# CIN tower on one core: shift tiles interleaved field by field over the partitions, squares made in the gather layout

## What was changed

The four groups of a shift tile no longer stand one after another on blocks of 32 partitions; partition 4k + g holds field k of group g. Group g now has the consecutive shifts 4g + 1 to 4g + 4 for a half of the shifts (`SPAN` = 4) instead of every fourth, so the rows that a partition loads follow one another in DRAM. The weights are laid out to match. The squares are made from the gathered tile (128 partitions x 256 columns) by ScalarE, their low part by GpSimd, and twelve small transfers bring the three parts to the 96 partitions of `squares_parts`. Waits change with them. In the first chunk the squares go through four transfers, too, and the addition of the layer-0 weights is one operation instead of three.

```diff
+SPAN = FIELDS // 2 // GROUPS
+SQUARE_MOVES = 3 * GROUPS
...
-        squares = relu1[0:FIELDS, :]
+        squares = cut[RING_CUT - 1][0:FIELDS, 1, :]
+        squares_full = sb("squares_full", [128, PER_GROUP * DIM])
+        squares_high = sb("squares_high", [128, PER_GROUP * DIM], f32r)
+        squares_low = sb("squares_low", [128, PER_GROUP * DIM], f32r)
...
+            def low_squares(c):
+                pool.wait_ge(squares_made, number(c))
+                pool.tensor_tensor(squares_low[:, :], squares_full[:, :], squares_high[:, :].bitcast(f32),
+                                   ALU.subtract).then_inc(squares_low_made, 1)
...
                 low_part(c, ("b", 1))
+                if exists(ahead(c)):
+                    low_squares(ahead(c))
                 low_part(c, ("b", 2))
...
             def load_shifts(c, to, lo, hi, done):
                 x = twice(c)
                 for g in range(GROUPS):
-                    s = GROUPS * lo + g + 1
-                    src = x[s:s + FIELDS, :]
-                    rows = bass.AP(src.tensor, src.offset, [[COLS, FIELDS], [GROUPS * COLS, hi - lo], [1, COLS]])
-                    sp.dma_start(to[g * FIELDS:(g + 1) * FIELDS, :, :], rows).then_inc(done, 16)
+                    src = x[SPAN * g + lo + 1:SPAN * g + lo + 1 + FIELDS, :]
+                    rows = bass.AP(src.tensor, src.offset, [[COLS, FIELDS], [COLS, hi - lo], [1, COLS]])
+                    sp.dma_start(to[g::GROUPS, :, :], rows).then_inc(done, 16)
...
-                    sp.dma_start(x4[g * FIELDS:(g + 1) * FIELDS, :], x[0:FIELDS, :]).then_inc(x4_in, 16)
+                    sp.dma_start(x4[g::GROUPS, :], x[0:FIELDS, :]).then_inc(x4_in, 16)
+
+            def move_squares(c):
+                sp.wait_ge(squares_low_made, number(c))
+                if not is_one(c):
+                    sp.wait_ge(unit_used, count(order, c, "squares", 1))
+                w = PER_GROUP * DIM
+                for n, part in enumerate((squares_high, squares_high, squares_low)):
+                    for g in range(GROUPS):
+                        sp.dma_start(squares_parts[n * FIELDS:(n + 1) * FIELDS, g * w:(g + 1) * w].bitcast(f32),
+                                     part[g * FIELDS:(g + 1) * FIELDS, :].bitcast(f32)).then_inc(squares_in, 16)
...
             def step(c):
                 if exists(ahead(c)):
-                    sp.wait_ge(squares_made, number(c) + 1)
                     wait_stored(ahead(c))
...
-            def low_squares(c):
-                dve.wait_ge(squares_made, number(c))
-                dve.tensor_tensor(squares_parts[2 * FIELDS:, :], squares, squares_parts[0:FIELDS, :].bitcast(f32),
-                                  ALU.subtract).then_inc(squares_low_made, 1)
...
-                pe.wait_ge(squares_low_made, number(c))
+                pe.wait_ge(squares_in, number(c) * (16 * SQUARE_MOVES))
...
             def square(c):
-                act.wait_ge(x4_in, number(c) * (16 * GROUPS))
...
-                act.activation(squares, x4[0:FIELDS, :], ACT.Square)
-                act.activation(squares_parts[0:2 * FIELDS, :], x4[0:2 * FIELDS, :], ACT.Square).then_inc(squares_made, 1)
+                p = c[1]
+                act.wait_ge(gathered[p], (c[0] + 1) * (16 * PER_GROUP))
+                if not is_one(c):
+                    act.wait_ge(squares_in, (number(c) - 1) * (16 * SQUARE_MOVES))
+                act.activation(squares_full[:, :], gath[p][:, :], ACT.Square)
+                act.activation(squares_high[:, :], gath[p][:, :], ACT.Square).then_inc(squares_made, 1)
...
-                act.wait_ge(squares_low_made, number(c) + 2 if exists(ahead(c)) else CHUNKS - 1)
+                if not is_zero(c):
+                    act.wait_ge(summed1, number(c))
                 act.activation(relu1[:, :], acc1[:, :], ACT.Relu, bias=b1_sb[:, 0:1]).then_inc(acc1_free, 1)
...
                 if exists(ahead(c)):
-                    act.wait_ge(summed1, number(c))
                     square(ahead(c))
```

More of the change, by code:

```diff
@@ L123, in dlrm_tower @@
         first_back_in = [sem(f"first_back_in{h}") for h in range(HALVES0)]
-        first_squares_made = sem("first_squares_made")
+        first_squared = sem("first_squared")
+        first_squares_in = sem("first_squares_in")
         first_made = sem("first_made")
@@ L149, in dlrm_tower @@
         squares_low_made = sem("squares_low_made")
+        squares_in = sem("squares_in")
         unit_used = sem("unit_used")
@@ L279, in first_shifts @@
         def first_shifts(g, lo, hi, h):
-            src = twice((0, 0))[GROUPS * lo + g + 1:GROUPS * lo + g + 1 + FIELDS, half(h)]
-            return bass.AP(src.tensor, src.offset, [[COLS, FIELDS], [GROUPS * COLS, hi - lo], [1, HALF]])
+            src = twice((0, 0))[SPAN * g + lo + 1:SPAN * g + lo + 1 + FIELDS, half(h)]
+            return bass.AP(src.tensor, src.offset, [[COLS, FIELDS], [COLS, hi - lo], [1, HALF]])
         block = ctx.enter_context(nc.Block())
@@ L303, in gather @@
                         pool.wait_ge(stored[p], (c[0] + p - 1) * (16 * GROUPS))
+                    if isinstance(c[0], int) and c == (1, 0):
+                        pool.wait_ge(first_squared, 1)
+                    else:
+                        pool.wait_ge(squares_made, number(c) - 2)
                 pool.wait_ge(rows_ready, number(c) + 1)
@@ L324, in _ @@
                 gather((n // 2, n % 2))
+            def low_squares(c):
+                pool.wait_ge(squares_made, number(c))
+                pool.tensor_tensor(squares_low[:, :], squares_full[:, :], squares_high[:, :].bitcast(f32),
+                                   ALU.subtract).then_inc(squares_low_made, 1)
             rows((1, 1))
+            low_squares((0, 1))
             low_part((0, 1), ("l0", 1))
             gather((1, 1))
+            low_squares((1, 0))
             pool.wait_ge(dve_low_made, count(dve_lows, (1, 0), ("l0", 0)))
@@ L386, in _ @@
                 for g in range(GROUPS):
-                    rows = slice(g * FIELDS, (g + 1) * FIELDS)
-                    sp.dma_start(front[0][rows, 0:PAIR, half(h)], first_shifts(g, 0, PAIR, h))\
+                    sp.dma_start(front[0][g::GROUPS, 0:PAIR, half(h)], first_shifts(g, 0, PAIR, h))\
                         .then_inc(first_front0_in[h], 16)
+                if h == 0:
+                    sp.wait_ge(first_squared, 1)
+                    w = PER_GROUP * DIM
+                    for g in range(GROUPS):
+                        sp.dma_start(squares[:, g * w:(g + 1) * w], squares_full[g * FIELDS:(g + 1) * FIELDS, :])\
+                            .then_inc(first_squares_in, 16)
             store((0, 1))
@@ L394, in _ @@
             sp.wait_ge(first_made, first(1, ("l0", 1)))
-            sp.wait_ge(first_squares_made, HALVES0)
             load_x4((0, 1))
@@ L398, in _ @@
                 for g in range(GROUPS):
-                    rows = slice(g * FIELDS, (g + 1) * FIELDS)
-                    sp.dma_start(back[rows, :, half(h)], first_shifts(g, FRONT, SHIFTS, h))\
+                    sp.dma_start(back[g::GROUPS, :, half(h)], first_shifts(g, FRONT, SHIFTS, h))\
                         .then_inc(first_back_in[h], 16)
+            move_squares((0, 1))
             store((1, 0))
@@ L404, in _ @@
             sp.wait_ge(unit_made, count(pairs, (0, 1), ("l0", 1)))
-            sp.wait_ge(squares_made, 1)
             wait_stored((1, 0))
@@ L409, in _ @@
             load_front((1, 0), 1)
+            move_squares((1, 0))
             sp.wait_ge(first_made, len(FIRST))
@@ L423, in step @@
                     load_front(ahead(c), 1)
+                    move_squares(ahead(c))
                 if exists(after(c)):
@@ L524, in _ @@
             dve.wait_ge(w0_in, 48)
[L525 to L528, removed]
+            dve.tensor_tensor(w0_stage, w0_stage, w0_mi_stage, ALU.add).then_inc(w0_ready, 1)
             dve.wait_ge(w_high_ready, 1)
@@ L541, in _ @@
             product((0, 1), ("l0", 1))
-            low_squares((0, 1))
             low_part((0, 1), ("l0", 0))
@@ L547, in _ @@
             product((1, 0), ("l0", 1))
-            low_squares((1, 0))
             low_part((1, 0), ("l0", 0))
@@ L565, in step @@
                     product(ahead(c), ("l0", 1))
-                    low_squares(ahead(c))
                 low_part(c, ("a", 3))
@@ L576, in _ @@
             pe.wait_ge(w1_in, 32)
-            pe.wait_ge(w0_ready, 3)
+            pe.wait_ge(w0_ready, 1)
             def first_use(h, unit):
@@ L590, in first_squares @@
             def first_squares(h):
-                pe.wait_ge(first_squares_made, h + 1)
+                pe.wait_ge(first_squares_in, 16 * GROUPS)
                 pe.matmul(acc0[:, half(h)], w0_sq_sb[:, :], squares[:, half(h)], start=False, stop=False)
@@ L745, in _ @@
             act.activation(w0_sq_parts[2 * FIELDS:, :], w0_sq_sb[:, :], ACT.Copy).then_inc(w_high_ready, 1)
-            act.wait_ge(w0_ready, 3)
+            act.wait_ge(w0_ready, 1)
```

(39 more changed lines are left out.)

## The computation

```python
def _cin_forward(inputs, Ws, bs):            # inputs: (1024, 32, 64)
    x0 = h = inputs
    for i in range(2):
        z = jnp.einsum('bhd,bmd->bhmd', h, x0).reshape(batch, H * M, dim)
        out = jnp.einsum('bcd,oc->bod', z, Ws[i]) + bs[i][None, :, None]
        out = jax.nn.relu(out)
        if i == 0:
            h = out[:, :64, :]
            finals.append(out[:, 64:, :])
        else:
            finals.append(out)
    return jnp.sum(jnp.concatenate(finals, axis=1), axis=-1)
...
h = jnp.concatenate([z, dense_ctx], axis=1)
h = jnp.maximum(h @ W_top1 + b_top1, 0.0)
h = jnp.maximum(h @ W_top2 + b_top2, 0.0)
y = h @ W_top3
```

## The kernel as it stood

| | |
|---|---|
| median of 3 runs | 2034.13 us (2033.67 to 2034.53) |
| the profiled execution, its span | 2033.31 us, 2031.5 us |
| TensorE busy | 2009.6 us (99%) |
| VectorE busy | 1950.3 us (96%) |
| ScalarE busy | 1704.3 us (84%) |
| GpSimd busy | 1671.5 us (82%) |
| mean busy share of the 16 DMA engines, hardware queue | 73.2% |
| one step, from one sum over layer 1 to the next on VectorE | 1000.58 to 1031.12 us, 30.54 us |
| four rounded matmuls, start to the next start | 1000.10 to 1001.01 us, 0.91 us |
| GpSimd's wait for VectorE's layer-0 low part in that step | 2.88 us |
| landing of a 256 KB load of `front`, median | 6.0 us |

### One profiled run, no edit

The page is one execution under the profiler, slowest core; times in us unless marked ns, Lnnn a source line. Parts: engine busy times, 40 slices in busy tenths (PEclk is TensorE's granted clock), DMA queues, the critical chain, the costliest instruction groups (busy, mean ns, idle before and its releaser), DMA issues.

```text
span 2031.5 us, 28187 instructions
## 1 busy us (share of the span) xinstructions
PE 2009.6 (99%) x6984; PEld 1311.1 (65%) x6984; DVE 1950.3 (96%) x977; ACT 1704.3 (84%) x3095; POOL 1671.5 (82%) x828
## 2 busy tenths in 40 slices
PE   7899999999999999999999999999999999999999
PEld 3566666666666666666666666666666666666664
DVE  4899999999999999999999999999999999999991
ACT  4789888888888888888888888888888888888872
POOL 2688988988988988988988988988988988988850
PEclk9999999999999999999999999999999999999999
DMA  8977877877877877777777777777777778778740
GB/s 191 193 162 161 177 167 159 177 168 159 174 167 162 174 165 164 173 164 166 172 166 165 171 165 166 171 166 166 169 167 167 170 166 168 168 165 170 168 93 0
DMA packets 122274, 330.19 MB, mean 163 GB/s; under 512 B 25873, under 2 KB 42417, under 8 KB 122258
## 3 DMA queue, kind: packets, MB, share of 16 engines
q1 hardware_dynamic: 111986, 318.43, 73.2%
q0 software_dynamic: 8192, 8.40, 2.2%
q10 hardware_dynamic: 2080, 3.17, 0.6%
HBM read 313.12 MB, written 16.78 MB: 162 GB/s over the span
## 4 chain that ended last, share of the span: by engine, by line
PE 94%; DMA 2%; ACT 1%; issue 1%; POOL 1%; SPq 1%; DVE 1%; DVEq 0%; ACTq 0%; POOLq 0%
PE acc L597 93%; DMA x_twice<-gath 1%; PE h_a L672 1%; PE acc L672 1%; PE h_b L672 1%; POOL low L319 0%; ACT acc L730 0%; POOL gath L307 0%; DVE whole L478 0%; ACT h_b L711 0%; DMA gath<-in_tables,rows_sb 0%; ACT high L692 0%; SPq L400 0%; ACT h_a L721 0%; SPq L366 0%
## 5 line engine op out<-in xcount | busy, mean ns | idle before, releaser
L319 POOL TENSOR_TENSOR low<-cut,high 128x1024 fp32r<-128x1024 f32 x504 | 1194.0, 2402 | 240.3 <-PE acc L597 98.0
L692 ACT ACTIVATE high<-cut 128x2048 fp32r<-128x2048 f32 x378 | 725.4, 1919 | 148.9 <-DVE cut L478 140.3
L597 PE MATMUL acc<-whole,w_sb 128*128 128x512 f32 x1764 | 797.5, 592 | 0.0
L597 PE MATMUL acc<-high,w_high 128*128 128x512 f32 x1512 | 552.9, 447 | 5.0 <-ACT h_a L721 2.5
L597 PEld LDWEIGHTS acc<-whole,w_sb 128*128 128x128 f32 x1764 | 333.3, 189 | 321.7 <-issue 302.0
L307 POOL DMA_INDIRECT gath<-in_tables,rows_sb x256 | 469.2, 1833 | 69.9 <-issue 62.1
L597 PE MATMUL acc<-high,w_low 128*128 128x512 f32 x1512 | 468.2, 391 | 0.0
L597 PE MATMUL acc<-low,w_high 128*128 128x512 f32 x1512 | 405.8, 390 | 3.5 <-POOL low L319 2.8
L597 PEld LDWEIGHTS acc<-high,w_high 128*128 128x128 f32 x1512 | 279.9, 188 | 164.4 <-issue 115.4
L597 PEld LDWEIGHTS acc<-low,w_high 128*128 128x128 f32 x1512 | 284.1, 188 | 64.9 <-POOL low L319 4.0
L597 PEld LDWEIGHTS acc<-high,w_low 128*128 128x128 f32 x1512 | 284.2, 188 | 63.2
(11 more groups left out here) (62 smaller groups left out, 1179.0 us busy)
## 6 DMA issues: line engine op xcount, KB each, us to landing
front<-x_twice SPq DMA_DIRECT2D x504, 256.0 KB, 6.0
back<-x_twice SPq DMA_DIRECT2D x252, 512.0 KB, 8.6
x<-x_twice SPq DMA_DIRECT2D x252, 128.0 KB, 2.6
x_twice<-gath SPq DMA_DIRECT2D x256, 64.0 KB, 1.6
gath<-in_tables,rows_sb POOLq DMA_INDIRECT x256, 7.2
back<-x_twice SPq DMA_DIRECT2D x8, 256.0 KB, 12.7
front<-x_twice SPq DMA_DIRECT2D x8, 128.0 KB, 5.9
front<-x_twice ACTq DMA_DIRECT2D x8, 128.0 KB, 7.7
```

Source lines behind the costliest of these rows:

```text
L319: op = pool.tensor_tensor(l[:, e, :], made(c, unit)[:, e, :], h[:, e, :].bitcast(f32), ALU.subtract)
L597: last = pe.matmul(acc[:, cols], w, x[:, cols], start=start, stop=stop)
L692: act.activation(h[:, 0:n, :], made(c, unit)[:, 0:n, :], ACT.Copy).then_inc(high_made, 1)
```

## Expected

VectorE paced the 30.54 us step, with TensorE alone pacing after the change; 62 x 0.30 = 18.6 us saved, the start zero to two microseconds worse, gave 2,016 us, 2,007 to 2,028 in 8 cases of 10.

## Timing with the edit

Faster: a run takes 0.75% less time than it did.

The changed kernel takes 2018.88 us (median of four runs, 2018.56 to 2019.03) against 2034.2 us before: ratio 0.9925, 95% interval [0.9908, 0.9942]. The profiled execution has a span of 2017.2 us against 2031.5 us.

What follows compares the result with a forecast made beforehand.

Steps and rivals of the forecast that it cites:

- 18.6 us off the steps: Over 62 steps: 0.30 us of TensorE's waiting saved in each, 18.6 us in all.
- zero to two microseconds worse: At the kernel's start: the extra transfers were put at zero to two microseconds of added time.
- loads that step over the partitions by four: Layer 0's first product: loads landing later than 6.0 us, about 1 us wait per step, about 2,065 us; slower 0.06.
- VectorE is busy end to end and waits for nobody: In each step before the change: VectorE has no waits, so it paces the 30.54 us.
- GpSimd idles 2.88 us per step: In each step: GpSimd's idle time has room for the 256-column subtraction of about 0.6 us.
- TensorE then paces alone: Each step after the change: TensorE needs 30.24 us, VectorE about 29.3 us, so only 0.30 of 1.2 us comes through.
- the prediction's sum: TensorE's entry into layer 0: four whole-precision records and a rounded pair should take 2.17 us, against 2.35 us seen.

## Review

### Why the prediction was right, and where it was not

**The total was right, 2018.88 us for 2,016, and that was luck: two errors cancelled.** The prediction took 18.6 us off the steps and put the start, up to the first sum over layer 1, at zero to two microseconds worse. Of the 14.3 us that the profiled executions differ by, 8.7 us come from 61 steps (30.55 to 30.41 us) and 5.7 us from a start that got shorter.

**Main cause.** The start is shorter because the loads of the shift tiles, spread over the partitions, land sooner (4.2 us for 6.0 us), and a step is shorter because VectorE is rid of the squares' subtraction, less what GpSimd pays for it. The two parts of the change were run apart. The new layout alone, with the squares made as before (from a small tile of their own, which costs two more loads per chunk), takes 2029.51 us against 2034.2: the first sum comes 6.4 us earlier, while a step stays at 30.57 us. The squares' move alone, on the old layout, takes 2037.25 us: 3 us slower. Both together take 2018.88 us. So the move is worth 10.6 us (2029.51 - 2018.88) where the loads are short, and nothing where they are not: on the old layout its twelve extra transfers per step bring the DMA queue to 81.3%, and VectorE waits 80.7 us in total for `front`; on the new one the queue is at 53.3%.

**What makes the loads short is the spread over the partitions.** The prediction had it the other way round: loads that step over the partitions by four as the way in which the time gets worse. With consecutive shifts kept but the groups put back on blocks of 32 partitions the kernel took 2039.34 us; the packets were the same 118,435, and their share of the queue 78.4% in place of 53.3%. Consecutive shifts alone, in the kernel before, took a third of the packets away and left the time at 2033.66 us. The Trainium skill, SBUF — State Buffer, section "Door 1: The DMA port swizzle", says that partitions 0 to 31 reach 8 of SBUF's 16 DMA ports; by its rule (an estimate from it) every fourth partition from 0 to 124 reaches all 16. The runs agree in direction: a 256 KB load of `front` lands in 4.2 us spread and 5.5 us in blocks.

**That VectorE is busy end to end and waits for nobody was the first step that failed.** Its record of the first layer-0 product hid a wait: 2.80 us where the operation takes 2.28 us, ending 2.15 us behind GpSimd's subtraction. VectorE's operations with two SBUF inputs (layer 0's products and all low parts) and GpSimd's instructions that read SBUF (its subtractions and gathers) take turns. So a step was made of two phases: before, 11.25 us of such operations on VectorE and 19.04 us of subtractions on GpSimd, with 0.26 us between them, which is the step of 30.55 us.

**That GpSimd idles 2.88 us per step, and so has 0.6 us to spare for the subtraction, is the step that cost the gain.** Those 2.88 us were GpSimd's wait for the end of VectorE's phase. The work went from one phase to the other: 1.2 us off VectorE's, 0.7 us onto GpSimd's, and the last of the four gathers of a step now meets VectorE's last low part and ends 0.82 us behind it, so that 0.83 us lie between the phases where there were 0.26 us. Phase by phase: -1.35 on VectorE, +0.63 on GpSimd, +0.57 between, -0.15 us per step; measured are -0.14 us. Doing the same subtraction twice on GpSimd took 2061.41 us, 0.66 us more per step for 0.70 us more work: there was no room. With it on VectorE instead, 128 partitions by 256 columns in the gather layout, the kernel took 2013.71 us and a step 30.26 us.

**That TensorE then paces alone, at 30.54 - 0.30 = 30.24 us, was right as a floor and wrong for this kernel.** Two runs reached 30.26 us: the changed kernel with the subtraction on VectorE, and the kernel before with the subtraction left out of its loop (2018.5 us). In both, TensorE's entry into layer 0 (four whole-precision records and a rounded pair) takes 2.18 us, where the prediction's sum needs 2.17 us, and the pair behind it 0.63 us: TensorE no longer waits for ScalarE there. In the changed kernel they take 2.21 and 0.72 us, and its step stays 0.15 us above that floor.

Left open: the taking of turns was not lifted in any run; it rests on the ends of the records, which are the same in every step, and on the three runs that made GpSimd's phase longer or shorter, or VectorE's shorter. Why spread loads are faster is not shown beyond the page's rule, and the spread without consecutive shifts was not run.

### What to carry to other kernels

When an engine shows no idle time, compare the records of one shape: a record that is longer than its twins, and ends a fixed time behind another engine's, is a wait in disguise. Work moved between VectorE and GpSimd is free only if the two may really run at once; operations on two SBUF tiles on the one and SBUF reads on the other take turns, so count what it adds to the one turn and takes from the other: here 0.7 us on GpSimd left half of the gain, and the same subtraction on VectorE gave all that TensorE allowed. Before a change that adds transfers, look at which partitions the loads go to: the same bytes in the same packets cost a third less of the queue (53.3% for 78.4%) when each transfer went to every fourth of the 128 partitions and not to 32 adjacent ones.

### What was not expected of the hardware

- A VectorE record grew from 2.28 us to 4.05 us (4.73 us with the second subtraction on GpSimd) with no wait shown; a gather on GpSimd grew from 0.94 us to 3.03 us in the same way, and all gathers together from 469 to 594 us, which is most of what took GpSimd from 82% to 91% busy.
- A transfer of 256 KB to 32 partitions four apart landed in 4.2 us, to 32 adjacent ones in 5.5 us, with the same packets.
- Merging the rows, 81,954 packets for 122,274, left the queue's share at 71.6% after 73.2% and the time unchanged.
- The chain that ended last was 96% TensorE in the changed kernel, though 0.70 us more on GpSimd per step cost 42.5 us: the chain does not tell a TensorE that waits a little at every step from one that paces.
